# Fuse-weight load issued after the third float tile instead of after the tenth

### What is the reference?

```python
xn = layernorm(x)
# s: the float part
approx_up = xn @ up_w.T
delta = xn @ gate_w.T - local_point
approx_out = approx_up @ local_approx_output.T
for idx in range(G):
    m = idx + 1
    tmp = delta**m / factorial(m) * approx_up      # m > 4: only where |delta| <= 2.5
    approx_out += tmp @ fuse_weight[:, :, idx].T
s = approx_out + silu(xn @ ffn_gate_w.T) * (xn @ ffn_up_w.T) @ ffn_down_w.T
# g: the ternary part, int32 weights with float scales
g = silu((silu(xn @ gate_q.T) * (xn @ up_q.T)) @ down_q.T)
return x + s * g
```

### Which lines change?

The load of the fuse weights moves in SyncE's order of issue: it goes out ahead of the wait and the load of tile 17, behind those of tiles 14 to 16, instead of behind tile 23. Nothing else changes.

```diff
+FUSE_BEFORE = JA + 3
...
             for t in range(1, TILES):
                 if t == LOCAL:
                     sp.dma_start(lraw[:, :], wlocal).then_inc(s_local, 16)
+                if t == FUSE_BEFORE:
+                    sp.dma_start(fraw[:, :, :].rearrange("p m h -> p (m h)"), wfuse).then_inc(s_fuse, 16)
                 if t == JA:
                     sp.dma_start(dsb[:, :], dscale).then_inc(s_ds, 16)
...
                     sp.dma_start(raw[:, t % RAW, :], wB[:, (t - JA) * CHUNK:(t - JA + 1) * CHUNK])\
                         .then_inc(s_raw[t % RAW], 16)
-            sp.dma_start(fraw[:, :, :].rearrange("p m h -> p (m h)"), wfuse).then_inc(s_fuse, 16)
```

### Where does the old version spend its time?

How to read it: one execution, slowest core, us unless ns; L and a number is a source line. 1 busy time by engine, 2 the same in 40 slices (tenths; PEclk the granted TensorE clock), 3 DMA queues, 4 the chain that set the end, 5 groups by cost and what they waited for, 6 DMA issues and landing times.

```text
span 117.4 us, 1939 instructions; the slowest of 8 cores (113.8 to 117.4 us)
## 1 busy us (share of the span) xinstructions
PE 104.9 (89%) x716; PEld 90.7 (77%) x716; DVE 68.2 (58%) x130; ACT 49.2 (42%) x104; POOL 43.6 (37%) x60
## 2 busy tenths in 40 slices
PE   6856799999999999999999999999999930999990
PEld 4546579888888877889999999999999810778980
DVE  0754273768888864378886675598988430000552
ACT  5283343445544446577775376364271420000000
POOL 2005625446744448100000000099999999000000
PEclk9997559999999999999999999999999998559997
DMA  2999999999999999999999899000000000000211
GB/s 91 209 251 315 317 314 318 338 335 312 329 337 310 331 323 325 324 333 339 329 312 276 214 276 347 34 0 0 6 0 0 0 0 0 0 0 0 86 54 45
DMA packets 4905, 22.69 MB, mean 193 GB/s; under 512 B 672, under 2 KB 928, under 8 KB 4768
## 3 DMA queue, kind: packets, MB, share of 16 engines
q1 hardware_dynamic: 4896, 22.56, 60.5%
HBM read 22.04 MB, written 0.52 MB: 192 GB/s over the span
## 4 chain that ended last, share of the span: by engine, by line
PE 52%; DMA 20%; POOL 19%; DVE 2%; SPq 2%; issue 2%; POOLq 1%; ACT 1%; DVEq 0%
PE gate L442 13%; PE up L442 13%; DMA fraw<-in_wfuse 11%; PE acc_a L479 11%; PE acc_b L496 10%; DMA raw<-in_wA 8%; POOL flo L261 7%; POOL fraw L256 7%; POOL fhi L259 4%; PE gate L496 2%; DVE wlo L331 2%; PE gate L534 1%; PE up L534 1%; POOLq L59 1%; SPq L200 1%
## 5 line engine op out<-in xcount | busy, mean ns | idle before, releaser
L241 POOL TENSOR_SCALAR wint<-raw 128x512 f16<-128x512 int32 x28 | 17.8, 653 | 25.0 <-DMA raw<-in_wA 21.0
L331 DVE TENSOR_TENSOR wlo<-raw,whi 128x512 fp32r<-128x512 f32 x30 | 22.7, 811 | 1.4 <-ACT whi L276 1.1
L305 ACT ACTIVATE hhi<-h 128x256 fp32r<-128x256 f32 x24 | 10.0, 417 | 31.2 <-DVE h L392 29.9
L398 DVE TENSOR_TENSOR hlo<-h,hhi 128x256 fp32r<-128x256 f32 x24 | 13.2, 550 | 11.2 <-ACT hhi L305 11.2
L276 ACT ACTIVATE whi<-raw 128x512 fp32r<-128x512 f32 x30 | 16.6, 616 | 0.0
L479 PE MATMUL acc_a<-whi,hhi 128*128 128x512 f32 x28 | 12.0, 430 | 0.0
L256 POOL TENSOR_SCALAR fraw<-fraw 128x512 f32<-128x512 f32 x1 | 0.6, 618 | 28.8 <-DMA fraw<-in_wfuse 28.8
L479 PE MATMUL acc_a<-whi,hlo 128*128 128x512 f32 x28 | 11.0, 392 | 0.0
L415 DVE TENSOR_TENSOR xn<-acc_b,lraw 128x256 f32<-128x256 f32 (+1 forms) x3 | 1.5, 511 | 15.0 <-PE acc_b L496 15.0
L261 POOL TENSOR_TENSOR flo<-fraw,fhi 128x512 fp32r<-128x512 f32 x7 | 9.7, 1383 | 0.6
L392 DVE SCALAR_TENSOR_TENSOR h<-up,vecs,sg 128x256 f32<-128x256 f32 x14 | 6.7, 480 | 4.8 <-PE up L442 3.3
(11 more groups left out here) (112 smaller groups left out, 223.0 us busy)
## 6 DMA issues: line engine op xcount, KB each, us to landing
raw<-in_wA SPq DMA_DIRECT2D x13, 768.0 KB, 12.2
raw<-in_wB SPq DMA_DIRECT2D x10, 768.0 KB, 8.8
fraw<-in_wfuse SPq DMA_DIRECT2D x1, 1792.0 KB, 13.3
xrow<-in_x SPq DMA_DIRECT2D x2, 256.0 KB, 3.0
raw<-in_wA SPq DMA_DIRECT2D x1, 512.0 KB, 6.8
lraw<-in_wlocal SPq DMA_DIRECT2D x1, 512.0 KB, 10.6
raw<-in_wA SPq DMA_DIRECT2D x1, 256.0 KB, 7.9
dsb<-in_dscale SPq DMA_DIRECT2D x1, 256.0 KB, 8.6
```

Of the source, the lines that this page charges most:

```text
L241: pool.tensor_scalar(wint[:, t % HI, part], ints[:, part], 1.0, 1.0, ALU.mult, ALU.mult).then_inc(s_int, 1)
L305: act.activation(hhi[:, t % HB, :], h32[:, t % 2, :], ACT.Copy).then_inc(s_hhi, 1)
L331: dve.tensor_tensor(wlo[:, b % LO, part], raw[:, t % RAW, part], whi[:, t % HI, part].bitcast(F32), ALU.subtract).then_inc(s_wlo, 1)
L398: dve.tensor_tensor(hlo[:, t % HB, :], h32[:, t % 2, :], hhi[:, t % HB, :].bitcast(F32), ALU.subtract)\
```

### What were the times without the change?

| what | value |
|---|---|
| time, median of 3 runs (lowest to highest) | 117.31 us (116.93 to 117.46) |
| profiled execution, slowest core / all cores | 117.4 us / 113.8 to 117.4 us |
| mean granted TensorE clock, all cores | 0.937 to 0.970 |
| busy share: TensorE, VectorE, ScalarE, GpSimd | 89%, 58%, 42%, 37% |
| GpSimd idle before its first use of `fraw` (L256) | 28.8 us, until the fuse load |
| GpSimd on the fuse weights | 76.22 to 99.73 us |
| SyncE, issues of the ten float tiles | 37.72 to 62.78 us |
| median from issue to landing of a float tile | 8.8 us |
| start of one float tile's gate products to the next one's | 4.21 us (80.73 to 84.94) |
| TensorE's last matmul ends / the span ends | 114.25 us / 117.4 us |

### What was expected?

The prediction took TensorE's end to be bound by its wait for GpSimd's split of the late-loaded fuse weights. Taking off 4.99 + 2.7 = 7.7 us gave 109.6 us; 1.5 us of new waits made 111.1; predicted 111.0 us, range 109.2 to 113.4.

### What happened to the run time?

New time over old: 0.9715, so faster.

The changed kernel takes 112.97 us (median of 4 runs, 112.09 to 113.70) against 117.38 us for the kernel before in the same comparison (116.93 to 118.04). The ratio of the compared runs is 0.9715, with a 95% interval of 0.9658 to 0.9771; applied to 117.31 us that is 113.97 us. So the change saves 3.3 us by the ratio and 4.4 us by the medians. The profiled execution took 113.21 us, with spans of 108.4 to 111.3 us on the eight cores. Some executions of a kernel count as slow (over 1.5% above its fastest, or with one die behind the other): ratios and their intervals leave them out, while the medians in the experiments take every run.

A forecast was written before the change was run, and what follows sets the result against it.

The forecast's parts named there:

- the gap and the clock behind it: Ahead of TensorE's last products: 4.99 us idle for GpSimd, then 13 matmuls at the lower clock, 2.7 us; both go.
- the later tiles: Tiles 17 to 23 land some 5 to 6 us later behind the fuse load; little wait expected, the split runs two ahead.
- VectorE beside GpSimd: Start of float stage: VectorE rounds take 4.81 against TensorE's 4.21 us; five lose 3.0 us, half hidden by a 1.5 us lead.
- the 7.7 us that leave the end: At TensorE's last products: 4.99 us gap plus 2.7 us slow matmuls come off the end, giving 109.6 us.
- the 1.5 us that come back: In TensorE's float stage: new waits for VectorE slowed by GpSimd, 1.5 us, giving 111.1 us.

### Why was the prediction right in its mechanism and wrong in its size?

**The main cause.** The kernel before ended as it did because the fuse weights were the last load: GpSimd could not start on them before 72 to 76 us and worked 23 us, and TensorE stood idle for its result. With the load issued early, but GpSimd held back until its old start, the kernel took 118.0 us against 116.8 us for the kernel before, with a gap of 5.3 us on TensorE. With the load issued early and GpSimd free to start, it took 113.0 to 113.2 us and the gap was gone. So the saving comes from GpSimd's earlier end, and nothing of it from the order of the loads as such.

**Right: the gap and the clock behind it both go.** The forecast took away 4.99 us of idle time and 2.7 us for 13 matmuls at the lower clock. In the changed kernel the last products follow without a gap and the first 24 take 5.44 us on every core. That the clock is a cost of its own was shown by filling the old gap with 40 matmuls on zeros: the last products began no earlier, yet the kernel took 115.15 us instead of 116.83 us (ratio between 0.962 and 0.985). Behind an idle gap of 5 us the granted clock was 0.50 of the full one, 1.2 GHz, and the matmuls came 0.43 us apart; in the gap filled with zeros and behind it the granted clock (core 1) was 1.00, 2.4 GHz, and they came 0.23 us apart. The Trainium skill ("TensorE: Matmul & The Clock Gate", section "What's actually happening") says that the array's clock is halved when it idles and restored by activity; these rows agree.

**Right so far as shown: the later tiles cost little.** The forecast expected little wait from tiles that land 5 to 6 us later. A float tile landed 13 us after its issue instead of 8.6 us. With equally late tiles and GpSimd held back, TensorE's float stretch was 42.33 to 42.41 us, as in the kernel before, although ScalarE waited up to 2.1 us for one of them. In the changed kernel itself ScalarE waited for one late tile too, 0.2 to 0.5 us on three cores in one profile and 0.5 to 1.2 us on all eight in another. Whether that adds to TensorE's loss there was not tested; it is not what makes the largest ones, since the cores that lost 3.5 and 2.9 us had no such wait.

**Right in kind, too small: VectorE beside GpSimd.** The forecast had five rounds of VectorE, one for each tile, at 0.6 us over TensorE's pace, 3.0 us, half of it hidden by a lead, so 1.5 us of new waits. Five rounds took 24.73 us instead of 21.05 us, which is 3.7 us, and TensorE's float stage, from its first gate product to its last product of `down(22)`, grew by 1.6 to 3.5 us (median 1.9, slowest core 2.9; in a second profile median 1.5, slowest core 2.7). That GpSimd causes this is shown by two runs with the same early load and equally late tiles. In the one in which it started about 10 us later (65 to 68 us instead of 55 to 57 us), TensorE kept its pace of 4.21 us a tile up to 82 us and waited only behind that. In the one in which it started at 74 to 76 us, with too few tiles left for the lead to run out, the float stage took what it did before. I had expected the first of these to be rid of the waits; it was not, and at 113.16 us it was as fast as the change. VectorE's lead is bounded by the order of its own work, so starting GpSimd that much later moves the loss without removing it. The forecast held that this had cost nothing before because VectorE was far ahead. That is half of it: its lead was bounded in the same way, but only three slow rounds were left (75.33 to 89.92 us), 2.0 us over TensorE's pace, and the lead covered them. Why one core loses 1.6 us and another 3.5 us was not tested. In the first profile the two that lose most are those on which GpSimd started before VectorE's third float tile (3.6 us for its three subtractions, against 1.9 to 2.7 us on the other six).

The Trainium skill ("SBUF — State Buffer", section "Who interferes with whom") says that a VectorE instruction with two inputs in SBUF contends with a GpSimd instruction that reads SBUF. The trace fits: the subtraction with two SBUF inputs took 677 to 1786 ns an instruction in the changed kernel, while the product that reads one input from PSUM stayed at 0.41 us beside GpSimd.

**Wrong: the 7.7 us that leave the end.** The step that failed was to read the gap (4.99 us) and the slow matmuls (2.7 us) on the slowest core of one profiled execution and to take them off the time of other executions. That execution was slower than the timed ones. The time is the slowest core's span and about 1.8 us: 113.21 against 111.3 us in the changed kernel, 116.11 against 114.3 us in a second profile of the kernel before. So its span of 117.4 us does not belong to a time of 117.3 us, and in 30 other executions of the kernel before the slowest span was 113.7 to 116.5 us. In the second profile gap and slow clock cost a core 5.25 to 7.72 us, median 5.9 us, where the median of the first was 7.6 us. And the core with the 7.72 us was the one that ended last. With each core's own cost taken off, another core would end last, at 107.7 instead of 114.3 us: I estimate 6.6 us off the end there, not 7.7 us.

**Wrong with it: the 1.5 us that come back, and so the size of the saving.** The forecast let the lead hide half of VectorE's loss. That was about right for a median core (1.9 and 1.5 us in two profiles of the changed kernel), but the time goes by the core that ends last, and that one lost 2.9 and 2.7 us. An estimate from these terms is 6.6 less 2.7 to 2.9, 3.7 to 3.9 us. The forecast saving was 6.3 us, the measured one 3.3 us by the ratio and 4.4 us by the medians; the median span of the cores fell from 113.15 us in the second profile of the kernel before to 108.8 us, 4.35 us.

That the spans of the two first profiles differ by 6.1 us (117.4 to 111.3 us), about what the forecast took off, is luck. On their slowest cores 8.15 us of gap and slow clock went and 2.9 us came back, and the float stage began at 51.32 instead of 52.16 us, a difference no larger than that between the cores of one execution.

### What carries over to other kernels?

When the last engine of a kernel waits for a side job, move that job's input forward in the load queue as far as the main stream's landing slack allows: here 1.8 MB ahead of seven tiles cost TensorE nothing while the side job itself was held back. Then price what the side job does to the engines that it now runs beside, and over the lead they can hold and for as many rounds as it now lasts, on the core that loses most. And before a saving is read from one profile of a kernel on eight cores, compare its slowest span with the timed runs: here gap and slow clock cost the median core 7.6 us in the one profile and 5.9 us in the other.

### What did the runs show of the hardware that was not expected?

- The time of the kernel is 1.74 to 1.93 us above the slowest core's span in every run where both are listed, of the kernel before, of the changed one and of the experiments.
- The cores of the kernel before spread over 2 to 4 us in one and the same execution (112.1 to 114.3 us in one, 113.8 to 117.4 us in another), though TensorE's float stage, first gate product to last product of `down(22)`, is equal on all of them to about 0.1 us; the spread lies in the start (the float stage begins at 49.5 to 50.6 us in the one, 49.9 to 52.2 us in the other) and in the end.
- Waiting longer for GpSimd was not the mirror of the change: with the early load and the late start the kernel was 1.3% slower than before. In its profile GpSimd started at 73.7 to 76.2 us, against 72.3 to 73.7 us in the second profile of the kernel before.
